# New orders of steps on five engines, in one fused kernel of two attention and two feed-forward layers

## The chip, the cores and the metric

The kernel runs as one program on the 8 cores of one Trainium2 chip. Each core works on its own eighth of the batch, with all the weights, and there is no traffic between cores. The metric is the device time in microseconds (us) of the slowest core.

## The reference

The input x and the context are each 64 x 64 x 256 (batch, rows, length) in float32. Four layers follow one another, each added to x:

```
x = x + gamma * attention1(layernorm(x), ctx, ctx)   # 8 heads of 8 rows, a softmax over 256 keys per query column
x = x + moe(layernorm(x))                            # 16 experts, best 4 of 16 per row, and a shared one; width 128
x = x + attention2(layernorm(x), ctx, ctx)           # projections 64x64 over the rows, 8 heads of 32 columns
x = x + bitffn(layernorm(x))                         # 704 wide; weights quantised to -1, 0, 1; activations to 8 bits
```

In attention1 queries, keys and values are the inputs themselves, cut into heads. In the last layer each weight matrix is scaled by the mean of its absolute values before it is rounded, and each activation row by its largest absolute value.

## The kernel before

A core has 8 batch entries and works on them in four *units* of two, so that a unit is a 128 x 256 tile (`xr`), with its context (`cx`). The work of a unit is cut into *steps*, and a step is named by the unit, a letter and a number: `1H4` is step 4 of stage H of unit 1. What each engine does is a list of such steps, written out by hand in `ORDER` (line 49). `run` (line 432) walks an engine's list in order and calls a handler for each step; an engine never takes a later step first. The semaphore waits are inside the handlers, so they go with a step wherever it stands. An order changes when things happen and never what is computed. A step of one name can have parts on several engines.

The letters that matter here:

- N, I, L on SP: the requests for inputs (xN0 is x, xN1 the context, 128 KB each), for constants (0I1: the projection weights of the second attention, in four small DMAs, after POOL has zeroed their place) and for weights. 0L0 to 0L8 are the gate and up weights in nine groups (the first 256 KB, the others 512); they go through four staging places, so from the fifth on each waits until POOL is done with the group four before. 0L9 is the down weights `wd` (2,176 KB), 0L10 and 0L11 the last layer's.
- U on ACT and POOL: a group of gate and up weights is split into a rounded high part (ACT, line 607) and the rest (POOL, line 571), which gives float32 precision from fast matmuls.
- A: the norm ahead of the first attention, and the split of its input and context into high and low parts. For units 1 to 3 the rows go out to DRAM (`send_rows`, line 439; step 1P0 and 1P1 of unit 1 are on ACT's own DMA queue) and come back in another layout (`fetch_rows`, line 451; 1P2, 2P0, 3P0). For unit 0 PE does it (O).
- K: the context transposed into `vpad`, the values. H: scores in two-bank score buffers (line 1195) and their maxima on DVE (line 870), eight steps a unit. M: the maxima transposed. X: the scores again, transposed, with the maxima taken off, and their exponentials on ACT (line 649). V: the weighted sums into `OD` (line 1251). G: `OD` is copied by ACT (line 659) and turned. F: the quotient on DVE (lines 902 to 905).
- R: norm and router. E, Y, T, Z: an expert pair, by gate and up matmuls (line 1300, 12 or 6 of them), tanh on ACT (line 686) and product on DVE (lines 947, 963), transposition (line 1308), and the down product (line 1320), which needs `wd` at its first use. J: the sum is added.
- C and D: the second attention and the last layer. C2 is the key and value projection (lines 1332, 1334), which ACT copies out (lines 726, 729). D24 is the transposition of the quantised hidden rows in two halves (line 1420), D25 the last product (line 1427) and its addition on DVE (line 1108). D13, D15, D28 and others are DVE's steps of it. Q and S are the last layer's weights: their absolute sums, clipping and rounding.
- W on PE: a *filler*, a matmul of ones with ones whose result nobody reads. It only keeps PE busy. The numbers of fillers have no meaning, except that W0 waits for the ones (unit 0) or the head sums (unit 3), and 3W20 for the second half of the hidden rows:

```python
                if u > 0 and k == 20:
                    pe.wait_ge(hc_ready.sem, hc_ready.at(u, 1))
                idle = Y[:, 3 * P:4 * P] if u == 0 else OD[:, 0:P]
                pe.matmul(idle, ones[:, :], ones[:, :], start=True, stop=True)
```

Each score buffer has a queue of users in PE's order (`score_buffers`, line 113). There are three buffers until unit 0's first expert, and then two. A step that takes a buffer first waits until the user before has been read (`score_turn`, line 1147):

```python
                before = score_user[(u, stage, k)][1]
                if RING and before is not None:
                    for sem, value in score_read(*before):
                        pe.wait_ge(sem, value)
```

So a changed order on PE also changes which step waits for which reader.

## Time and profile before

| what | value |
|---|---|
| median of 3 runs | 224.69 us (224.58 to 224.95) |
| the profiled execution | 224.76 us, span 222.9 us on core 4 |
| spans of the eight cores | 218.3 to 222.9 us |
| PE, DVE, ACT, POOL busy | 194.0, 163.8, 112.8, 38.5 us |
| ACT busy from 120 to 140 us | 7.78 us |
| POOL's subtraction for a full weight group (L571) | 2,243 ns mean |
| DVE's maxima of a score buffer (L870) | 1,219 ns mean |
| DVE idle just before the first reciprocal (L902, at 48.76 us) | 0.24 us |
| longest idle of PE from 110 to 160 us (L1177, at 117.74 us) | 0.69 us |
| fillers in PE's order | 24 in unit 0, 24 in unit 3 |

### The profile page before, as it was taken

How to read it: one execution, taken by the hardware profiler on the slowest of the kernel's cores; microseconds unless marked ns; L12 is line 12 of the kernel's file. 1: busy time of each engine (PE TensorE's matmuls, PEld its weight loads, DVE VectorE, ACT ScalarE, POOL GpSimd, SP SyncE). 2: the span in 40 equal slices, each digit the busy share in tenths (PEclk: the TensorE clock that was granted, in tenths of full speed). 3: DMA queues.
4: the chain of work that ended last, by engine and by line, in shares of the span. 5: the costliest groups of instructions: out<-in, count | busy, mean ns of one | idle time of the engine just before them, and what ended most of it. 6: DMA issues, size and time to landing. Idle time of an engine off the chain costs nothing.

```text
span 222.9 us, 3938 instructions; the slowest of 8 cores (218.3 to 222.9 us)
## 1 busy us (share of the span) xinstructions
PE 194.0 (87%) x1384; PEld 139.0 (62%) x1384; DVE 163.8 (73%) x447; ACT 112.8 (51%) x234; POOL 38.5 (17%) x43
## 2 busy tenths in 40 slices
...
GB/s 114 256 315 301 239 268 207 185 112 206 188 71 3 0 3 76 47 143 3 47 3 1 0 6 3 1 3 19 29 0 3 0 1 1 3 0 24 0 26 47
DMA packets 10139, 16.46 MB, mean 74 GB/s; under 512 B 2024, under 2 KB 7560, under 8 KB 9864
## 3 DMA queue, kind: packets, MB, share of 16 engines
...
q8 instruction: 11, 0.18, 0.3%
q14 instruction: 8, 0.07, 0.1%
...
## 4 chain that ended last, share of the span: by engine, by line
PE 58%; DVE 22%; DMA 6%; SPq 5%; issue 4%; ACT 3%; POOL 1%; ACTq 0%; DVEq 0%
PE GU L1300 19%; PE Y L1320 8%; PE OD L1251 7%; DVE mneg L870 5%; SPq L526 4%; DVE taken L902 3%; PE S L1227 3%; DMA proj<-in_w_proj 3%; PE GU L1308 2%; PE S L1195 2%; PE GU L1332 2%; DMA taken<-od_sb 2%; PE OD L1145 2%; PE Y L1145 2%; DVE late L1082 1%
## 5 line engine op out<-in xcount | busy, mean ns | idle before, releaser
L1300 PE MATMUL GU<-wgu_h,yT_split 128*128 128x512 f32 (+1 forms) x144 | 53.2, 419 | 0.3
L1320 PE MATMUL Y<-wd,work 128*128 128x256 f32 x136 | 35.1, 384 | 0.1
L870 DVE TENSOR_REDUCE mneg<-S 128x4 f32<-128x1024 f32 x27 | 32.2, 1219 | 3.4 <-PE S L1195 2.9
L649 ACT ACTIVATE E<-S 128x1024 f32<-128x1024 f32 x30 | 29.7, 1026 | 7.8 <-PE S L1227 5.2
L1300 PEld LDWEIGHTS GU<-wgu_h,yT_split 128*128 128x128 f32 x144 | 27.6, 195 | 9.7 <-issue 2.2
L1300 PE MATMUL GU<-wgu_l,yT_split 128*128 128x512 f32 (+1 forms) x72 | 28.3, 393 | 0.0
L1320 PEld LDWEIGHTS Y<-wd,work 128*128 128x128 f32 x136 | 23.9, 190 | 4.1 <-issue 0.8
L686 ACT ACTIVATE work<-GU 128x256 f32<-128x256 f32 (+1 forms) x36 | 13.4, 373 | 24.4 <-PE GU L1300 24.4
L947 DVE SCALAR_TENSOR_TENSOR work<-work,GU 128x256 f32<-128x256 f32 (+1 forms) x36 | 14.5, 402 | 12.7 <-ACT work L686 12.4
L695 ACT COPY work<-GU 128x256 f32<-128x256 f32 (+1 forms) x36 | 12.9, 362 | 21.2 <-PE GU L1308 20.8
L571 POOL TENSOR_TENSOR wgu_l<-late,wgu_h 128x1024 fp32r<-128x1024 f32 (+1 forms) x9 | 20.0, 2243 | 11.0 <-ACT wgu_h L607 10.9
L1251 PE MATMUL OD<-E,vpad 128*32 128x256 f32 x256 | 20.4, 447 | 0.0
L963 DVE SCALAR_TENSOR_TENSOR work<-work,cw,GU 128x128 f32<-128x128 f32 x64 | 19.3, 344 | 0.9
L562 POOL TENSOR_TENSOR c_rstd<-c_ve,mhalf 128x1 f32<-128x1 f32 x4 | 2.2, 547 | 77.9 <-DVE c_ve L838 77.9
L1300 PEld LDWEIGHTS GU<-wgu_l,yT_split 128*128 128x128 f32 x72 | 14.2, 198 | 1.7
L1308 PE MATMUL GU<-ident,work 128*128 128x128 f32 x68 | 13.9, 283 | 0.4 <-DVE work L963 0.2
L870 DVE TENSOR_REDUCE mneg<-GU 128x4 f32<-128x1024 f32 x5 | 6.1, 1218 | 9.8 <-PE S L1195 9.8
L1145 PE MATMUL Y<-ones 128*128 128x128 f32 x48 | 10.5, 360 | 2.0 <-DVE ones L788 2.0
L1195 PE MATMUL S<-aug 24*128 24x256 f32 x108 | 9.8, 377 | 2.8 <-DVE taken L903 1.4
L1251 PEld LDWEIGHTS OD<-E,vpad 128*32 128x32 f32 x256 | 7.5, 121 | 6.9 <-issue 3.6
L1308 PEld LDWEIGHTS GU<-ident,work 128*128 128x128 f32 x68 | 8.6, 142 | 5.1 <-DVE work L963 1.4
L1227 PE MATMUL S<-aug 26*128 26x256 f32 (+1 forms) x120 | 10.6, 370 | 0.6 <-DVE yT_split L889 0.3
...
## 6 DMA issues: line engine op xcount, KB each, us to landing
...
wd<-in_w_d SPq DMA_DIRECT2D x1, 2176.0 KB, 13.1
...
late<-in_w SPq DMA_DIRECT2D x1, 1408.0 KB, 8.0
...
```

The source lines that it names most:

```text
L571: pool.tensor_tensor(wgu_l[:, group(k)], stage_at[k % 4][:, 0:n], wgu_h[:, group(k)].bitcast(F32), ALU.subtract).then_inc(split_l.sem, 1)
L649: act.activation(E[m % 2][:, g0:g0 + 2, :, :].rearrange("p a b c -> p a (b c)"), score_buffer(u, "X", k)[:, :, :], ACT.Exp, scale=float(DH ...
L870: dve.tensor_reduce(dst, score_buffer(u, "H", k)[:, :, :].rearrange("p v (c l) -> p v c l", c=2), AX.X, ALU.max, negate=True).then_inc(s1_ ...
L947: dve.scalar_tensor_tensor(g1[m % 2][:, 0:gates], th[m % 2][:, 0:gates], 1.0, GU[m % 2][:, 0:gates], ALU.add, ALU.mult).then_inc(g1_ready. ...
L963: ins = dve.scalar_tensor_tensor(h[m % 2][:, i * P:(i + 1) * P], g1[m % 2][:, i * P:(i + 1) * P], cw[u % 2][:, e:e + 1], GU[m % 2][:, (2 + ...
L1145: pe.matmul(idle, ones[:, :], ones[:, :], start=True, stop=True)
L1195: ins = pe.matmul(dst[i][:, v, c * L:(c + 1) * L], qaug[u % 2][r, s, c * P:(c + 1) * P], kaug[u % 2][r, s, :], start=True, stop=True)
L1227: ins = pe.matmul(dst[i][:, v, c * L:(c + 1) * L], kaug[u % 2][r, s, c * P:(c + 1) * P], qaug[u % 2][r, s, :], start=True, stop=(u > 0))
L1251: ins = pe.matmul(OD[32 * g:32 * g + 32, half], vpad[u % 2][:, c, at:at + 32], E[m % 2][:, g, c, :], start=(s == 0 and c == 0), stop=(s % ...
L1300: ins = pe.matmul(GU[m % 2][:, 0:width], b[:, c, :], a[:, at:at + width], start=(i == 0), stop=(i == len(parts) - 1))
L1308: ins = pe.transpose(GU[m % 2][:, i * P:(i + 1) * P], h[m % 2][:, i * P:(i + 1) * P], ident[:, :])
L1320: ins = pe.matmul(Y[:, 0:L], hT[m % 3][:, i * P:(i + 1) * P], wd[:, e, :], start=(e == 0), stop=(e == NX - 1))
```

## The change

All five orders are new. The steps are the same in number and kind, apart from the fillers: 19 in place of 24 in unit 0, 15 in place of 24 in unit 3, at other places and under other numbers. Nothing outside `ORDER` is changed. In words:

- SP: 3N1 comes third, 1N1 later; 0L2 after 0L4, so that seven 128 KB tiles and 0L0 are ahead of 0I1 (before: five tiles and 0L2, 0L0, 0L1). 0L9 is behind 1M0, the maxima of unit 1.
- POOL: 0I1 ahead of 0A0, 0U0 ahead of 0I2 (the zeroing of `kmask` and `v1`, which DVE's 0I3 waits for), 3A0 ahead of 0U3, 3D2 ahead of 2D17.
- ACT: 0U0 ahead of 0O0, 0K0 after it; 1P1 behind 1C2, 1A3, 0U2 and 0U3; 0Q1 ahead of 0E0; 0Q3 to 0Q5 in unit 1's experts.
- DVE: 0A3 ahead of 0I0; 0I3 ahead of 1A2; 0I5 and 1A3 behind the first maxima; 2A2 and 2A1 ahead of 0M0; 0Q0 behind 1H6; 0R4 ahead of 1M0; 0Q3 to 0Q5 behind 0Y6; 1D25 straight after 3D8.
- PE: 0O0 and 0O1 ahead of 0K0; both 0C2 and 1C2 between 0H0 and 0H2; the filler ahead of 0G0 gone, two behind it, none in 1H4 to 1H6 where there were seven; in unit 3's end 2D25 stands behind 3W20, and two fillers in place of ten stand between them and 3D24.

The diff, cut to the start and the end of the long orders:

```diff
 ORDER = {
     "SP": """
-    0N0 0N1 1N1 2N0 0L2 1N0 0L0 0L1 0I1 0L3 2N1 0L9 0L4 3N0 0L6 0L5 0L7 0L8 2A2 2A3 0I0 3N1 2P0 0L10 0L11 1M0
-    3A2 2M0 3A3 1G0 3P0 2G0 3M0 3G0 0D25 1D25 2D25 3D25
+    0N0 0N1 3N1 2N0 0L0 1N1 1N0 2N1 0I1 3N0 0L1 0L3 0L4 0L2 0L5 0L6 2A2 0L7 2A3 0L8 0I0 2P0 0L10 0L11 1M0 0L9 2M0
+    3A2 3A3 1G0 3P0 2G0 3M0 3G0 0D25 1D25 2D25 3D25
     "POOL": """
-    0I0 0A0 0I1 0I2 1A0 0I3 2A0 0U0 0U1 0U2 0U3 0U4 0U5 0U6 0U7 0U8 3A0 0R0 0C0 1R0 2R0 0D2 1C0 0D17 3R0 2C0 1D2
-    2D2 1D17 3C0 2D17 3D2 3D17
+    0I0 0I1 0A0 0U0 0I2 1A0 0U1 0U2 0I3 2A0 3A0 0U3 0U4 0U5 0U6 0U7 0U8 0R0 0C0 1R0 2R0 0D2 1C0 0D17 3R0 2C0 1D2 2D2
+    1D17 3C0 3D2 2D17 3D17
     "ACT": """
-    0A2 0A3 0K0 0O0 1A2 0U0 0U1 1A3 0U2 1P0 0C2 1P1 0U3 1C2 2A2 1K0 1P2 0U4 0X0 0X1 2A3 0X2 0X3 0U5 0X4 0X5 0X6
-    0U6 0X7 0U7 0G0 0U8 3A2 2K0 0R2 0R3 0Q0 0E0 0Q1 0E1 1X0 1X1 0T0 0T1 1X2 1X3 0E2 1X4 1X5 0E3 0T2 0Q3 0T3 0E4
+    0A2 0A3 0U0 0O0 1A2 0K0 1P0 0C2 0U1 1C2 1A3 0U2 0U3 1P1 0U4 2A2 0U5 1K0 1P2 2A3 0X0 0X1 0X2 0X3 0X4 0X5 0X6 0U6
+    0X7 0U7 0G0 0U8 2K0 3A2 0R2 0R3 0Q0 0Q1 0E0 0E1 1X0 1X1 0T0 1X2 1X3 0E2 0T1 1X4 1X5 0E3 0T2 3A3 0E4 0T3 0E5 0T4
...
     "DVE": """
-    0A0 0I1 0A1 0A2 0I0 0A3 0I4 0O1 1A0 1A2 0I3 0I5 1A1 0H0 1A3 0H1 2A0 0H2 0H3 0H4 0H5 0H6 0H7 0I2 2A2 0M0 2A1 3A0
-    2A3 1H0 1H1 1H2 1H3 0F0 0Q0 0R0 1H4 1H5 0R1 1H6 1H7 0R2 1M0 0R4 2H0 2H1 3A2 0R5 0E0 0R6 0Y0 0E1 0Y1 0S0 0Q3 0E2
+    0A0 0I1 0A1 0A2 0A3 0I0 0I4 0O1 1A0 0I3 1A2 0H0 0H1 1A1 2A0 0I5 0H2 0H3 1A3 0H4 0H5 0H6 0H7 2A2 2A1 0M0 3A0 0I2
+    2A3 1H0 1H1 1H2 1H3 0F0 0R0 1H4 1H5 0R1 1H6 0Q0 1H7 0R2 0R4 1M0 3A2 0R5 2H0 2H1 0R6 0E0 0Y0 0E1 3A1 0Y1 0S0 0E2
...
-    3D0 3D3 3D4 3D5 3D7 3D8 1D23 3D6 3D9 1D25 2D23 3D13 3D15 3D16 3D28 3D18 3D19 3D21 3D22 3D26 3D27 2D25 3D17 3D20
-    3D23 3D25
+    2D13 1D22 1D26 2D16 1D27 2D14 2D15 3C4 2D17 2D28 2D18 1D20 2D19 0D25 2D21 3C6 2D22 3C7 2D26 2D27 3C10 3D0 1D23
+    3D3 3D4 3D5 3D7 3D8 1D25 2D20 3D6 3D9 3D13 3D15 3D16 2D23 3D28 3D18 3D19 3D21 3D22 3D26 3D27 2D25 3D17 3D20 3D23
+    3D25
     "PE": """
-    0K0 0W0 0W1 0O0 0O1 0H0 0C2 0H2 1C2 0H4 0H6 1K0 0W2 0W3 0W4 0W5 0M0 0W6 0X0 0W7 0W8 0W9 0W10 0X2 0V0 0X4 0V1 0X6
-    0W11 0V2 1H0 0V3 1H2 0W12 0G0 0W13 2K0 0W14 1H4 0W15 0W16 0W17 0W18 0W19 0W20 1H6 0W21 0R1 0R3 1M0 2H0 0E0 0E1
-    1X0 0T0 0W22 0W23 0S0 0T1 1X2 1V0 0E2 1X4 0E3 0T2 0Z0 2H2 0Z1 0E4 2H4 0T3 0Z2 0E5 2H6 0Z3 0T4 1V1 0E6 2M0 1V2
+    0O0 0O1 0K0 0W0 0H0 0C2 1C2 0W42 0H2 0H4 0H6 0W3 1K0 0W35 0W30 0W5 0W4 0M0 0W46 0W37 0X0 0W32 0W36 0W43 0W39 0X2
+    0V0 0X4 0V1 0X6 0W33 0V2 1H0 0V3 1H2 0G0 0W31 0W40 2K0 1H4 1H6 0R1 0R3 1M0 2H0 0E0 0E1 1X0 0W41 0W38 0T0 0W20
+    0S0 0T1 1X2 0E2 1V0 1X4 0E3 0T2 0Z0 2H2 0E4 0Z1 2H4 0T3 0Z2 0E5 2H6 0T4 1V1 0E6 2M0 0Z3 1X6 0T5 0Z4 1V2 1V3 2X0
...
-    1D14 3Z4 3T7 3Z5 3T8 3Z6 3Z7 3Z8 2D11 2D12 3W0 3W1 3C3 2D14 3C4 3W2 3W3 3W4 3W5 0D25 3C6 3C7 3C9 3C8 1D24 3W6
-    2D24 3W7 1D25 3W8 3D11 3D12 3D14 2D25 3W9 3W10 3W11 3W12 3W13 3W20 3W21 3W22 3W23 3W24 3W25 3W26 3W27 3W28 3W29
-    3D24 3D25
+    3T8 3Z6 3Z7 3Z8 2D11 3W0 2D12 3C3 2D14 3C4 0D25 3W34 3C6 3W31 3W42 3C7 3C9 3C8 1D24 3W36 2D24 1D25 3W33 3D11
+    3W40 3W30 3D12 3D14 3W39 3W41 3W20 3W37 3W38 2D25 3W32 3W35 3D24 3D25
```

## Rows read from the trace of the kernel before

**Rows 1.** The view of all cores: span, mean granted TensorE clock.

```profile
core 1: 218.3 us, clock 0.930
...
core 4: 222.9 us, clock 0.916
```

**Rows 2.** Stretches, core 4: each engine's busy us (x count), then granted clock, DMA share, GB/s.

```profile
35.00:40.00 5.00, 5.00 (x60) 2.61 (x52) 0.00 (x0) 4.02 (x5) 2.36 (x1) 0.50 1.05 233
...
160.00:180.00 20.00, 19.54 (x102) 15.32 (x100) 16.19 (x56) 9.37 (x28) 1.09 (x2) 1.00 0.00 1
```

**Rows 3.** The chain that ended last: start us, us, engine, tile, line, count.

```profile
59.42 4.14 PE GU L1300 x12
...
104.71 2.30 PE GU L1300 x12
```

**Rows 4.** ACT's copy of the first head sums, core 4, from its timeline.

```profile
45.46 0.58 ACT L659 COPY od_sb<-OD 128x512 f32<-128x512 f32 x1 [1.40 <-PE OD L1251]
```

**Rows 5.** The same copy on core 1, from its timeline.

```profile
42.01 0.59 ACT L659 COPY od_sb<-OD 128x512 f32<-128x512 f32 x1 [0.26 <-PE OD L1251]
```

**Rows 6.** Timeline, PE, first 35 us.

```profile
14.26 2.04 PE L1332 MATMUL GU<-cx,proj 128*128 128x256 f32 x4 [2.29 <-DMA proj<-in_w_proj]
```

**Rows 7.** Timeline, ACT and its DMA queue, first 35 us.

```profile
10.61 0.62 ACT L607 CAST wgu_h<-late 128x512 fp32r<-128x512 f32 x1 [0.18 <-DMA late<-in_w_gu]
...
17.64 0.38 ACTq L444 DMA_DIRECT2D rows<-xs  x1
...
26.52 2.16 ACTq L459 DMA_DIRECT2D aug<-rows  x4
...
31.05 1.94 ACT L649 ACTIVATE E<-S 128x1024 f32<-128x1024 f32 x2 [1.28 <-PE S L1235]
```

**Rows 8.** The page, part 2: GB/s in 40 slices of the span.

```profile
GB/s 114 256 315 301 239 268 207 185 112 206 188 71 3 0 3 76 47 143 3 47 3 1 0 6 3 1 3 19 29 0 3 0 1 1 3 0 24 0 26 47
```

**Rows 9.** Timeline, POOL, first 60 us.

```profile
5.32 1.09 POOL L552 MEMSET kmask<- 128x1024 f32 x1
...
7.74 0.54 POOL L553 MEMSET v<- 128x528 f32 x1
```

**Rows 10.** Timeline, DVE, first 35 us: start, us, instruction, idle before and releaser.

```profile
14.40 1.21 DVE L870 TENSOR_REDUCE mneg<-S 128x4 f32<-128x1024 f32 x1
...
26.61 1.22 DVE L870 TENSOR_REDUCE mneg<-S 128x4 f32<-128x1024 f32 x1
```

**Rows 11.** DMA issues: out<-in, queue, count, KB each, median us to landing.

```profile
wd<-in_w_d SPq DMA_DIRECT2D x1, 2176.0 KB, 13.1
...
late<-in_w SPq DMA_DIRECT2D x1, 1408.0 KB, 8.0
...
rows<-xs SPq DMA_DIRECT2D x4, 128.0 KB, 4.7
...
rows<-xs ACTq DMA_DIRECT2D x2, 128.0 KB, 8.8
```

**Rows 12.** Timeline, PE, 34 to 75 us.

```profile
46.05 0.80 PE L1145 MATMUL Y<-ones 128*128 128x128 f32 x2
...
71.42 0.60 PE L1320 MATMUL Y<-wd,work 128*128 128x256 f32 x2
```

**Rows 13.** Timeline, SP's DMA queue, first 60 us.

```profile
59.17 1.25 SPq L466 DMA_DIRECT2D aug<-mT  x2
```

**Rows 14.** Timeline, PE, 196 to 223 us.

```profile
212.11 0.46 PE L1410 MATMUL S<-w1q,late 128*128 128x352 bf16 x2 [0.81 <-DVE xr L1108]
...
214.84 3.62 PE L1145 MATMUL OD<-ones 128*128 128x128 f32 x30
218.29 0.62 PE L1420 MATMUL S<-ident_bf,late 128*128 128x128 bf16 x6
```

**Rows 15.** Timeline, DVE, 184 to 223 us.

```profile
216.99 0.33 DVE L1036 TENSOR_SCALAR late<-late 128x320 bf16<-128x320 f32 x1
...
218.69 0.21 DVE L1103 TENSOR_SCALAR rs<-rs,wmean 128x1 f32<-128x1 f32 x1
```

More of the change, by code:

```diff
@@ new lines @@
+    0E6 1X6 1X7 0T5 1G0 2X0 0T6 2X1 0E7 0E8 2X2 2X3 0T7 0T8 2X4 2X5 2X6 2X7 0C3 1R2 1R3 0C5 2G0 1E0 0C6 1E1 1T0 1E2
+    1T1 2C2 1E3 1T2 0Q3 3K0 1T3 1E4 1E5 0Q4 1T4 1T5 1E6 2R2 1E7 1T6 0Q5 1E8 1T7 2R3 0D11 2E0 0D12 0D14 1T8 2E1 2T0
+    3X0 3X1 2E2 0D16 2T1 3X2 3X3 2T2 2E3 3X4 3X5 2T3 3X6 3X7 1C3 2E4 2E5 3G0 0D28 1C5 2T4 2T5 1C6 2E6 3C2 2T6 2E7
+    2E8 3R2 2T7 3R3 2T8 3E0 3E1 3T0 3T1 3E2 3E3 3T2 0D24 3E4 2C3 3T3 3T4 3E5 2C5 3E6 2C6 3T5 1D11 3T6 3E7 3E8 1D12
+    1D14 3T7 3T8 1D16 1D28 2D11 2D12 3C3 2D14 2D16 2D28 3C5 3C6 1D24 2D24 3D11 3D12 3D14 3D16 3D28 3D24
```

31 lines of the change are left out of this document (12 added, 19 removed).

## The prediction

> **What bounds the kernel now.** I read the view of all cores first. Core 4 spans 222.9 us with a mean granted clock of 0.916, core 1 spans 218.3 us at 0.930 [rows 1]; the time is that of the slowest core. Then I read the stretches of core 4. From 160 to 180 us PE is busy 19.54 of 20 us at full clock, so the middle of the kernel is bound by TensorE. From 35 to 40 us it is busy all the time too, but at a granted clock of 0.50 [rows 2], the level of 1.2 GHz. What the low level costs stands in the chain that ended last: twelve gate/up matmuls took 4.14 us when they ran low and 2.30 us when they ran at full [rows 3]. The lead of core 1 over core 4 arises there: ACT copies the first head sums at 45.46 us on core 4 and at 42.01 us on core 1 [rows 4, 5]; these 3.45 us are most of the 4.6 us between the spans. So there are three parts: a start until about 46 us that waits for loads, maxima and a slow PE; a middle in which PE is full; and a tail after 196 us of short dependent steps. The change has 14 fewer fillers (48 to 34) and the same other steps, so the middle can only move by new or removed waits. The sum is made against the profiled execution, 224.76 us (span 222.9), which is 0.07 above the median of 224.69.
>
> **Start: loads.** Before, unit 0's scores for the second slot wait behind its key/value projection, which waits until 14.26 us for the projection weights, 2.29 us of PE idle [rows 6]. Ahead of them SP had asked for five 128 KB tiles and 1,280 KB of gate/up weights (1,920 KB). After, it has asked for seven tiles and 256 KB, 1,152 KB. Gate/up group 0 landed just before ACT took it at 10.61 us [rows 7] with 1,408 KB asked for up to and with it, and the second and third of the page's 5.57 us slices moved 256 and 315 GB/s [rows 8]; 768 KB less is 2.5 to 3.1 us. I take the projection weights at 11.6 us. Group 0 itself now has 768 KB up to and with it instead of 1,408, so about 7.9 us.
>
> **Start: the maxima on DVE.** POOL now does group 0's subtraction ahead of four memsets, and DVE waits for these before the first maximum. Group 0 is cast at 7.9 to 8.5, subtracted until 9.7 (half of POOL's 2.24 us for a full group, in the table ahead), the memsets take 2.96 us [rows 9]: ready at 12.7. With 0.8 us of small DVE work the first maximum starts at 13.4 instead of 14.40 [rows 10]. The second one follows directly (15.7), then 2.4 us of norm and setup work, and slots 2 and 3 start at 18.1, when PE has done both projections, by 17.5, even at the low clock. Slots 4 and 5 wait for ACT's two key copies (2.2 us each, the second done at about 20.0), and run 21.0 to 23.3; 6 and 7 end at 25.6. Before, the last one ended at 27.83 [rows 10]. That is 2.2 us, and the two copies that DVE did ahead of the maxima's transposition save another 0.3.
>
> **Start: what is late next.** ACT. Its second send of unit 1's rows, before at 17.64, stands now behind a key copy, one input cast and two weight casts: 22.4 us. Unit 1's fetch, four issues of 2.16 us together, waits until these rows have landed, and the first exponential is queued behind it [rows 7]. Rows of 128 KB took 4.7 us on SP's queue and 8.8 on ACT's, while the down weights stood in the same DMA engines [rows 11]. Those are out of the way now, so I take 4.5 us. The last send is issued at about 23.0, landed at 27.5, the fetch is over at 29.7, and the first exponential starts at 30.1 instead of 31.05 [rows 7]. Bounds: with 8.8 us it starts at 34.4, a loss of 3.3; where the landing hides, PE sets the start at 28.5, a gain of 2.5. I take a gain of **1.0 us**.
>
> **First quotients.** The filler ahead of the turn of the head sums (0.80 us, started as the sums were ready) [rows 12] goes; DVE was idle for only 0.24 us ahead of the first reciprocal (the table ahead), so only **0.2 us** comes out of it. The seven fillers further on lie in a wait of PE for DVE and free nothing. The memset that DVE moves only changes places inside the chain of maxima of unit 1. Nothing there.
>
> **Down weights asked for late.** Before, asked for at 9.46 us, they landed 13.1 us later [rows 11], long before the first use at 71.42 us [rows 12]. Now they are behind the maxima of unit 1, whose two issues began at 59.17 and took 1.25 us [rows 13]; these begin 0.3 to 0.6 us later, as DVE does the router's step first. So the request goes out at about 60.8 on the clock of the kernel before (both ends move with the shift of the start). The price: 1,408 KB took 8.0 us from issue to landing at a time when nothing else was asked for ahead of it [rows 11]. If all of that grew with size it would be 12.4 us for 2,176; if only the 768 KB more are paid, at the 301 to 315 GB/s of two full slices [rows 8], 10.6. That is a landing at 71.4 to 73.2, by the old 13.1 at 73.9; the use stands at 71.42. Lower end: no wait. I take 11.3 us, nearer the second as nothing else is asked for then: 72.1, **0.7 us lost**, and not hidden, as PE takes its work in order and is full behind it. The third weight load of the last block is also asked for later (its memset is behind a maximum), and ACT now reads it before the first expert's tanh; it should land at about 61.9, ACT is through at 63.6, and DVE comes to that expert at 63.8: hidden, but with nothing to spare; 1 us more would show in full.
> The Trainium skill (DMA: Bandwidth & Descriptors, "Anatomy of one DMA") gives a DMA about 2.0 us and its bytes at 436 GB/s, for the path of the software queue. By that the down weights would take 7.1 us, land at 67.9, and the 0.7 us would not be lost: 222.1 in place of 222.8.
>
> **Middle.** DVE's first weight clipping (1.85 us) and ACT's first rounding (1.5) go from unit 0's experts to a later stretch in which ACT is busy 7.78 of 20 us (the table ahead). No stall of PE stood before them, so nothing comes back. The transposition of unit 3's context, which PE waited 0.69 us for (the table ahead), comes a step earlier. The many grouped pairs on DVE change no sum. I take **0.2 us gained**, between -1 and +1.
>
> **Tail.** In unit 3's last step 15 fillers, 30 records, run from 214.84 to 218.46 [rows 14]. The last of the second half's quantised rows is ready at 217.32 [rows 15], the first half's 0.66 us before, but their transposes start at 218.29 [rows 14]. After, PE has three fillers (0.24 us each), unit 2's down product (0.92), and two fillers behind the wait for the same hidden half at 214.4: done at 216.5, ahead of both. The first half is turned at 216.7, the second at 217.35; ACT's copy of it ends at 218.3, where before it ended at 219.56; the product's second half ends 0.7 us on, at 219.0. The scale on DVE is ready at 218.9 [rows 15], so it does not bind first, but no more than this is to be had. Before, the last DVE step started at 220.26: 1.25 us. DVE also closes unit 1 before two small steps, and PE's first product of unit 3, which waited 0.81 us for that [rows 14], starts 0.35 sooner; two column steps enter the chain for 0.25. Together **1.3 us gained**, with 0.6 and 1.8 as ends.
>
> **Sum.** 1.0 + 0.2 - 0.7 + 0.2 + 1.3 = 2.0 us. 224.76 - 2.0 = 222.8, or 222.7 against the median.
>
> **Rivals.**
> Clock lost (slower). The stretch between the first quotients and the experts loses seven of its fillers, the start some more. On core 4 the first dozen of the experts' matmuls ran low already, the later ones at full [rows 3]. If the clock rises only after 24 more of them, each dozen costs 1.84 us: 3.7 less the 2.0 gained, 226.4; with half of it 224.6. The sign turns at 2.0 / 1.84 x 12, 13 matmuls more at the low level. For it: the low level at the experts' start is there already. Against it: those fillers did not keep the clock up either.
> The Trainium skill (TensorE: Matmul & The Clock Gate, Part 1) says that the throttled state is the default and activity releases it, which speaks for this rival. The row of 35 to 40 us, full and still low [rows 2], shows that activity did not do so at once.
> Clock gained. The work before 20 us is denser, and a slowest core whose clock rises as on core 1 has up to 3.45 us more [rows 4, 5]: 219.3; half is 221.0. Against it: the slowest of eight is taken.
> ACT held by the rows. The 8.8 us above make the start lose 3.3 in place of gaining 1.0: 227.1.
> Down weights at the price of 13.1 us: 1.8 more, 224.5, no difference.
> Only the tail works: the start's gain ends in the wait of ACT, 223.7.
>
> **Chances.** The forecast 0.50, its own range 221.8 to 223.6; clock gained 0.14; only the tail 0.10; down weights at full price 0.08; clock lost 0.12; ACT held 0.06. A difference within 0.2% (0.45 us) can hardly be told from none here. Faster is the first three, 0.74; same is 0.08; slower 0.18. The range 220.0 to 225.6 leaves out the far parts of both clock cases and ACT held, under 0.2.
>
> **What would show it.** Right: the projection matmuls start near 11.6 us; the last maximum of unit 0 ends near 25.6; the first exponential at about 30, with an idle ACT ahead of it that a DMA ends; PE waits up to 1 us for the down weights before their first product; the last transposes start at about 216.7 less the shift, with no fillers between them and the quantised rows. Wrong: a projection still near 14 us, a gap of several us ahead of the first exponential or the first down product, a low granted clock beyond the experts' first matmuls, or an ending in which the scale on DVE comes last by far.

## The result, and the profile after

| | before | after |
|---|---|---|
| median | 224.61 us (224.46 to 224.95, 5 runs) | 215.98 us (213.75 to 216.84, 5 runs) |
| ratio | | 0.9593, 95% interval 0.9553 to 0.9633 |
| profiled execution, spans of the cores | 218.3 to 222.9 us | 208.6 to 211.8 us |
| mean over all cores and executions: span, granted clock | 220.6 us, 0.933 | 210.9 us, 0.946 |

The change takes 8.6 us off the slowest core; 2.0 were forecast, and 215.98 lies below the range (220.0 to 225.6). In the last row, before is the mean over the executions of it that stood beside all the experiments below. In some executions one die's cores run at a lower granted clock and longer; the ratios and all mean spans and mean clocks in this document leave these out. The profiled execution of the kernel after is the fastest of its five (213.75 us), so the marks below show 11.1 us between the two profiles where the medians show 8.6.

Line numbers of the kernel after are smaller by 2 than those of before, as its lists of orders are shorter (in the experiments by 1 or 2). The slowest core in its profile is core 7. The view of all cores, which answers to [rows 1]:

```profile
core 6: 208.6 us, clock 0.967
core 7: 211.8 us, clock 0.944
```

The timeline of core 7 up to the head sums and at the down weights (start us, us, instruction, idle before and releaser), which answers to [rows 5 to 7, 10, 12, 13]:

```profile
11.17 1.13 PE L1330 MATMUL GU<-cx,proj 128*128 128x256 f32 x4
...
12.96 1.22 DVE L868 TENSOR_REDUCE mneg<-S 128x4 f32<-128x1024 f32 x1
...
23.32 1.21 DVE L868 TENSOR_REDUCE mneg<-S 128x4 f32<-128x1024 f32 x1
...
20.00 0.38 ACTq L442 DMA_DIRECT2D rows<-xs  x1
...
20.94 1.99 ACT L605 CAST wgu_h<-late 128x1024 fp32r<-128x1024 f32 x2
...
24.48 1.05 ACT L605 CAST wgu_h<-late 128x1024 fp32r<-128x1024 f32 x1 [1.24 <-DMA late<-in_w_gu]
...
25.81 1.96 ACTq L457 DMA_DIRECT2D aug<-rows  x4
...
28.17 1.93 ACT L647 ACTIVATE E<-S 128x1024 f32<-128x1024 f32 x2
...
40.09 0.59 ACT L657 COPY od_sb<-OD 128x512 f32<-128x512 f32 x1 [0.26 <-PE OD L1249]
...
54.92 0.46 SPq L478 DMA_DIRECT2D wd<-in_w_d  x1
...
65.88 0.60 PE L1318 MATMUL Y<-wd,work 128*128 128x256 f32 x2
```

The projection no longer waits for its weights. The last maximum ends at 24.53 us (before 27.83), the first exponential starts at 28.17 (31.05), the first head sums are copied at 40.09 (45.46). The first down product has no wait ahead of it.

The DMA issues of that core, which answer to [rows 11] (KB each, median us to landing):

```profile
wd<-in_w_d SPq DMA_DIRECT2D x1, 2176.0 KB, 9.0
...
bias_b<-in_bias SPq DMA_DIRECT2D x1, 8.0 KB, 5.1
```

Four stretches of core 7 (busy us of PE, PEld, DVE, ACT, POOL, then granted clock, DMA share, GB/s), beside two of core 4 before that were not shown. First before:

```profile
12.00:16.00 4.00, 1.74 (x4) 1.50 (x5) 3.70 (x13) 2.40 (x3) 1.65 (x2) 0.59 1.06 320
16.00:20.00 4.00, 2.38 (x14) 1.77 (x14) 3.82 (x6) 2.67 (x7) 2.10 (x3) 0.50 0.96 318
```

and after:

```profile
12.00:16.00 4.00, 2.52 (x20) 2.08 (x18) 3.61 (x10) 2.41 (x7) 0.64 (x2) 1.00 0.99 278
16.00:20.00 4.00, 1.15 (x19) 0.74 (x18) 3.76 (x9) 3.45 (x9) 2.43 (x1) 1.00 0.62 229
...
35.00:40.00 5.00, 3.89 (x70) 2.03 (x62) 2.12 (x2) 4.70 (x5) 1.95 (x1) 1.00 0.74 241
160.00:180.00 20.00, 19.84 (x119) 15.58 (x119) 15.32 (x56) 7.25 (x21) 1.15 (x2) 1.00 0.00 1
```

Before, core 4 fell to the low level (1.2 GHz) between 12 and 16 us, and it was there from 35 to 40 us too [rows 2]; after, core 7 is at 2.4 GHz in these stretches, low between them (0.50 from 24 to 32 us) and low again ahead of and in the first experts (0.50 from 50 to 58 us). The other cores agree: from 16 to 20 us they were granted 0.50 to 0.93 before and 0.85 to 1.00 after, and from 28 to 32 us all eight had 0.50 before, while six of eight have 1.00 after. From the first exponential to the first head sums core 7 takes 11.92 us, where core 4 took 14.41; the means of the eight cores are 10.3 and 12.8.

Where the 11.1 us between the two profiled slowest cores lie, by marks that both timelines have. The last column is the gain between the means of all eight cores:

| stretch | before | after | gained | gained, all cores |
|---|---|---|---|---|
| to the first head sums copied | 45.46 | 40.09 | 5.4 | 5.0 |
| from there to unit 0's first expert on PE | 13.89 | 13.65 | 0.2 | -0.2 |
| to the first down product | 12.07 | 12.14 | -0.1 | -0.3 |
| to 3J0 (end of the last experts) | 125.45 | 121.62 | 3.8 | 3.8 |
| to the last addition on DVE | 23.39 | 21.64 | 1.8 | 1.8 |

The marks of the last two rows, 3J0 and the last addition, on core 4 before and then on core 7 after:

```profile
196.87 0.41 DVE L970 TENSOR_TENSOR xr<-xr,Y 128x256 f32<-128x256 f32 x1
...
220.26 0.48 DVE L1108 SCALAR_TENSOR_TENSOR xr<-S,rs,xr 128x256 f32<-128x256 f32 x1 [1.36 <-PE S L1427]
```

```profile
187.50 0.42 DVE L968 TENSOR_TENSOR xr<-xr,Y 128x256 f32<-128x256 f32 x1
...
209.14 0.48 DVE L1106 SCALAR_TENSOR_TENSOR xr<-S,rs,xr 128x256 f32<-128x256 f32 x1 [0.20 <-PE S L1425]
```

### The profile page after: what moved, and what is told of

The parts are those of the page before. It is cut to its first block, busy times and chain, and to the rows that moved or that the text cites. A ratio compares the mean times of both kernels' runs of the same rounds, so it can differ in the third digit from the quotient of the medians.

```text
span 211.8 us, 3884 instructions; the slowest of 8 cores (208.6 to 211.8 us)
## 1 busy us (share of the span) xinstructions
PE 183.8 (87%) x1356; PEld 134.0 (63%) x1356; DVE 163.4 (77%) x447; ACT 112.8 (53%) x234; POOL 38.8 (18%) x43
## 4 chain that ended last, share of the span: by engine, by line
PE 65%; DVE 19%; ACT 6%; issue 4%; DMA 2%; POOL 2%; SPq 1%; ACTq 0%; DVEq 0%
PE GU L1298 23%; PE Y L1318 12%; PE OD L1249 7%; DVE mneg L868 5%; PE GU L1306 4%; PE S L1225 4%; DMA late<-in_w_gu 2%; PE S L1193 2%; PE S L1348 1%; ACT E L647 1%; ACT kmask L727 1%; PE Y L1143 1%; DVE late L1080 1%; ACT wgu_h L605 1%; PE S L1367 1%
## 5 line engine op out<-in xcount | busy, mean ns | idle before, releaser
L1298 PE MATMUL GU<-wgu_h,yT_split 128*128 128x512 f32 (+1 forms) x144 | 53.8, 423 | 0.6 <-ACT work L693 0.5
L1318 PE MATMUL Y<-wd,work 128*128 128x256 f32 x136 | 34.4, 380 | 0.0
L868 DVE TENSOR_REDUCE mneg<-S 128x4 f32<-128x1024 f32 x26 | 31.0, 1217 | 0.6 <-PE GU L1193 0.3
L684 ACT ACTIVATE work<-GU 128x256 f32<-128x256 f32 (+1 forms) x36 | 13.4, 375 | 29.2 <-PE GU L1298 29.1
L1249 PE MATMUL OD<-E,vpad 128*32 128x256 f32 x256 | 17.8, 406 | 1.1 <-ACT E L647 1.1
L1193 PE MATMUL S<-aug 24*128 24x256 f32 x104 | 8.6, 347 | 6.0 <-ACT kmask L727 2.7
L868 DVE TENSOR_REDUCE mneg<-GU 128x4 f32<-128x1024 f32 x6 | 7.3, 1218 | 7.7 <-PE S L1193 7.7
L1193 PEld LDWEIGHTS S<-aug 24*128 24x128 f32 x104 | 5.2, 197 | 10.4 <-ACT kmask L727 2.9
L605 ACT CAST wgu_h<-late 128x1024 fp32r<-128x1024 f32 (+1 forms) x9 | 8.8, 997 | 3.4 <-DMA late<-in_w_gu 3.4
```

Of the source, the lines that this page charges most:

```text
L684: act.activation(th[m % 2][:, 0:gates], GU[m % 2][:, 0:gates], ACT.Tanh, scale=0.5)\
L868: dve.tensor_reduce(dst, score_buffer(u, "H", k)[:, :, :].rearrange("p v (c l) -> p v c l", c=2), AX.X, ALU.max, negate=True).then_inc(s1_ ...
L1193: ins = pe.matmul(dst[i][:, v, c * L:(c + 1) * L], qaug[u % 2][r, s, c * P:(c + 1) * P], kaug[u % 2][r, s, :], start=True, stop=True)
L1249: ins = pe.matmul(OD[32 * g:32 * g + 32, half], vpad[u % 2][:, c, at:at + 32], E[m % 2][:, g, c, :], start=(s == 0 and c == 0), stop=(s % ...
L1298: ins = pe.matmul(GU[m % 2][:, 0:width], b[:, c, :], a[:, at:at + width], start=(i == 0), stop=(i == len(parts) - 1))
L1318: ins = pe.matmul(Y[:, 0:L], hT[m % 3][:, i * P:(i + 1) * P], wd[:, e, :], start=(e == 0), stop=(e == NX - 1))
```

## Experiments: the three parts, one at a time

The new orders are put in by stretch, all engines together where a part needs it. The start ends with 2K0 on PE (so the fillers around 0G0 belong to it), with the 0U8 behind 0G0 on ACT, with 1H3 on DVE and, but for 0L9 and 2M0, with 2P0 on SP; the tail begins with 2D11 on PE and 3J0 on DVE. The diffs show one engine's lines.

**e_start**, the new start alone:

```diff
 PE
-0K0 0W0 0W1 0O0 0O1 0H0 0C2 0H2 1C2
+0O0 0O1 0K0 0W0 0H0 0C2 1C2 0W42 0H2
...
 SP
-0L10 0L11 1M0 3A2
+0L10 0L11 1M0 0L9 3A2
```

> The new orders only as far as the first head sums (on every engine, with the fillers up to there), and the down weights asked for behind the maxima of unit 1; from there on the old orders. Theory (three parts that add up): the first maxima end 3.3 us sooner and the first head sums are copied at about 40 us instead of 45.5 on the slowest core, and all of that reaches the end: 219 to 220.5 us. Rival (the start only makes PE wait later, and the middle gives the gain): the head sums come sooner but PE waits for the down weights or the exponentials of unit 1, and the time stays above 222.

Measured: 221.65 us, ratio 0.9883 (0.9843 to 0.9923), between the ranges of the theory and of its rival. Mean span of the cores 216.6, 4.0 less than before; mean clock 0.956 against 0.933.

**e_middle**, the new orders from there to the last 3Z, down weights early as before:

```diff
 DVE
-1J0 0D28 1C0 2E3 2Y3 2E4 2Y4 1C1 1C4 2E5 2Y5
+1J0 2E2 2Y2 1C0 2E3 2Y3 1C1 2E4 2Y4 2E5 2Y5 1C4
```

> The old orders until the first head sums and from the sum of unit 3's experts on, the new ones between them, with their fillers; the down weights asked for early, as before. Theory (the middle has a gain of its own): from the first down product to the sum of unit 3's experts 3 to 3.8 us less than before, the time 221 to 222 us. Rival (the middle was faster only because it began earlier, with the start's loads behind it): within 0.5 us of before.

Measured: 222.44 us, ratio 0.9913 (0.9887 to 0.9939); mean span 2.5 less, mean clock 0.918. From the first down product to 3J0 it takes 121.8 us, as in the full change (121.6).

**e_tail**, the new orders from there on:

```diff
 PE
-3D12 3D14 2D25 3W9 3W10 3W11 3W12 3W13 3W20 3W21
+3D12 3D14 3W39 3W41 3W20 3W37 3W38 2D25 3W32 3W35
```

> The old orders everywhere but in the last part: PE's from the transposition of unit 2's quantised rows in the last layer on, DVE's from the sum of unit 3's experts on and POOL's last steps are new, with their fillers. Theory: 1.75 us between the sum of unit 3's experts and the last addition, so 222.8 to 223.2 us; the transpositions of unit 3's hidden rows start with the quantised rows. Rival (the tail is bound by DVE's scale and gives less): under 1 us.

Measured: 223.23 us, ratio 0.9945 (0.9922 to 0.9969). From 3J0 to the end 21.6 us against 23.4.

What follows: start 3.0, middle 2.2, tail 1.4 us on the slowest core, 6.6 of the 8.6. By mean spans 4.0, 2.5 and 1.4, 7.9 of 9.7. The rest shows only together: middle and tail are worth 5.7 us of mean span behind the new start and 3.9 behind the old one. Part of it lies between the first head sums and the first down product. By the means of all eight cores of the profiles, this stretch takes 25.5 us before and 26.4 with the new middle alone, at a mean granted clock of 0.84 and 0.75; behind the new start it takes 25.8 us with the old middle and 25.9 with the new one (0.87 and 0.79). So the new middle pays 0.9 us there behind the old start and 0.1 behind the new. Why, and where the rest lies, was not isolated.

## Experiments: the down weights' request

**wd_late_only**, the kernel before with that request alone moved:

```diff
 SP
-2N1 0L9 0L4
+2N1 0L4
...
-0L10 0L11 1M0 3A2
+0L10 0L11 1M0 0L9 3A2
```

> The kernel before with one step of SP's order moved: the down weights are asked for behind the maxima of unit 1. Theory (the late request only pays for the new orders, whose first steps stand behind later loads; in the old ones the start waits for the projection weights, which are asked for ahead of it): within 0.5 us of before, 224.2 to 225.0, with the weights landing about 9 us after the request, by 70 us, ahead of their use at 71.4. Rival (the late request frees the loads for everyone): 1.5 us or more faster. Prediction's term: 0.7 us slower by a wait for the landing.

Measured: 226.75 us, ratio 1.0130 (1.0079 to 1.0181), slower; the theory (within 0.5 us) and the rival both fell. Its core 1 from 12 to 16 us:

```profile
12.00:16.00 4.00, 2.05 (x16) 1.58 (x16) 3.63 (x14) 1.81 (x3) 1.65 (x2) 1.00 0.30 101
```

The room is there, 101 GB/s where the same core moved 352 before, and the requests behind do not fill it: they wait for POOL, DVE and ACT, whose orders are old. Unit 1's rows do land sooner:

```profile
rows<-xs ACTq DMA_DIRECT2D x2, 128.0 KB, 2.1
```

That is 2.1 us in place of 8.0 to 8.9, and yet the first exponential still starts at 30.0 to 31.8 us (29.8 to 31.1 before): in the old orders it does not wait for these rows. That explains no gain. It does not explain a loss of 2 to 3 us on the slowest core (0.7 us by mean spans, and the six executions spread from 224.96 to 228.46); PE waits 0.4 us for the down weights, and the rest stays open.

**e_start_wd_early** and **after_wd_early**, the new start and the whole change with the request early:

```diff
 SP
-0I1 3N0 0L1 0L3 0L4
+0I1 3N0 0L1 0L9 0L3 0L4
```

> As the run before, but the down weights are asked for where the old order had them in relation to their neighbours, among the first gate and up groups. Theory (the start's gain comes from the order of the scores and not from the late request): within 0.7 us of that run. Rival (the late request is what frees the loads and the rows of unit 1): the rows land 7 to 9 us after their request instead of about 4, ACT takes the first exponential at 31 us or later, and 2 to 4 us of the start's gain are lost.

> The kernel after with the down weights asked for among the first gate and up groups again. Theory (DVE's split of unit 2's context, ahead of the maxima's copy, waits for ACT, and ACT for a weight group that is behind the down weights in the DMA engines): as with the start alone, the maxima's copy comes 6 us later than in the kernel after and the time is 222 to 224 us. Rival (the rest of the new orders takes the delay up): under 219.

Measured: 228.97 us, ratio 1.0183 (1.0139 to 1.0226), and 223.19 us, ratio 0.9953 (0.9928 to 0.9978). So within the new orders the late request is worth 7.2 us (7.3 in the start alone, where the rival had said 2 to 4), most of the whole gain. The second run's theory named the queue of waits and its range held. The timeline of after_wd_early, core 4, shows it:

```profile
8.36 0.43 SPq L478 DMA_DIRECT2D wd<-in_w_d  x1
8.83 21.34 SPq L476 DMA_DIRECT2D late<-in_w_gu  x5
...
26.35 1.04 ACT L605 CAST wgu_h<-late 128x1024 fp32r<-128x1024 f32 x1 [5.94 <-DMA late<-in_w_gu]
26.35 0.38 ACTq L442 DMA_DIRECT2D rows<-xs  x1
...
29.95 1.13 DVE L852 TENSOR_TENSOR xs<-cx,xs 128x256 fp32r<-128x256 f32 x1 [4.11 <-ACT xs L620]
...
33.57 1.94 ACT L647 ACTIVATE E<-S 128x1024 f32<-128x1024 f32 x2 [0.21 <-PE S L1233]
```

The weight groups land behind the down weights. ACT waits 5.94 us for 0L2's at 0U2. Its cast 2A2 is queued behind that, DVE's 2A2 needs this cast, and 0M0 stands behind it on DVE: the exponentials start at 33.6 us in place of 28.2, though the last maximum ends at 25.3, nearly as early as in the change. Unit 1's second send stands behind the same wait (26.35 us in place of 20.00), so its rows are late as well, and ACT is done with their fetch and a cast only at 33.4. In the old orders 0L2 is the first weight group that SP asks for, ahead of the down weights, and DVE's 2A2 found its cast done.

**after_wd_mid** and **after_wd_consts**, the change with the request somewhat earlier, behind the last gate and up group or behind the small constants:

```diff
 SP
-0L8 0I0 2P0 0L10 0L11 1M0 0L9
+0L8 0L9 0I0 2P0 0L10 0L11 1M0
...
 SP
-0L8 0I0 2P0 0L10 0L11 1M0 0L9
+0L8 0I0 0L9 2P0 0L10 0L11 1M0
```

> The changed kernel (215.98) with the request for the down weights behind the last group of gate and up weights (0L8), ahead of the last layer's, instead of behind 1M0. With it right behind 0L1 the time was 223.19. Theory A (what the late request frees is the way of the gate and up weight groups and of the rows of units 1 to 3 in the first 30 us; behind 0L8 is late enough): 215.2 to 216.8. Rival B (it must also be clear of the rows of unit 2 and the head maxima of unit 1): 217.5 to 221.

> The changed kernel (215.98) with the request for the down weights behind the three small constants (0I0: gamma_b, gw, bias_b), ahead of unit 2's rows and the last layer's weights. Behind 0L8, three requests earlier, it gave 220.28, where DVE's first reciprocal waited 7.53 us for bias_b, landing at 48.42 us behind the down weights. Theory A (that wait is the whole difference): no wait for a constant at the first reciprocal, 215.0 to 216.8. Rival B (the down weights must also be clear of the rows of unit 2 or the od rows): 217.5 to 220.

Measured: 220.28 us, ratio 0.9817 (0.9772 to 0.9862), and 222.13 us, ratio 0.9873 (0.9841 to 0.9905). The first, core 6, timeline and DMA issues:

```profile
32.64 0.67 SPq L478 DMA_DIRECT2D wd<-in_w_d  x1
...
48.42 1.76 DVE L900 RECIPROCAL taken<-S 128x256 f32<-128x256 f32 x1 [7.53 <-DMA bias_b<-in_bias]
```

```profile
bias_b<-in_bias SPq DMA_DIRECT2D x1, 8.0 KB, 14.1
```

Eight kilobytes asked for behind the down weights take 14.1 us instead of 5.1, and DVE's first reciprocal, whose head sums were copied at 37.7 us, waits for them. That agrees with the Trainium skill (DMA: Bandwidth & Descriptors, "Queues, rings and completion order"), by which each DMA engine takes the descriptors of a ring in their order.

With the constants ahead, core 6 of after_wd_consts has no such wait, and others in its place:

```profile
57.89 0.80 PE L1193 MATMUL S<-aug 24*128 24x256 f32 x8 [3.17 <-DMA aug<-rows]
...
61.07 1.38 ACT L698 ACTIVATE w1q<-late 128x1408 bf16<-128x1408 f32 x1 [7.77 <-DMA late<-in_w]
...
66.22 0.33 PE L1306 MATMUL GU<-ident,work 128*128 128x128 f32 x1 [2.98 <-DVE work L954]
```

```profile
wd<-in_w_d SPq DMA_DIRECT2D x1, 2176.0 KB, 18.1
...
late<-in_w SPq DMA_DIRECT2D x1, 1408.0 KB, 15.2
```

Unit 2's rows and the last layer's weights now land late, ACT's 0Q1 waits for the latter ahead of the first tanh, and PE waits behind ACT. Theory A fell both times (about 216 expected), and B has the right cause, though the second time lies above its numbers. Of the four places tried, the three ahead of these copies each make a consumer wait, and only behind 1M0 does the trace show nobody waiting behind the down weights.

## Experiments: which orders of the start need each other

**start_sp** and **start_engines**, SP's new start with the other engines' old one, and the reverse (down weights late in both):

```diff
 SP
-0N0 0N1 1N1 2N0 0L2 1N0 0L0 0L1 0I1 0L3 2N1
+0N0 0N1 3N1 2N0 0L0 1N1 1N0 2N1 0I1 3N0 0L1 0L3 0L4 0L2
...
 ACT
-0A2 0A3 0K0 0O0 1A2 0U0 0U1 1A3 0U2 1P0 0C2 1P1 0U3 1C2
+0A2 0A3 0U0 0O0 1A2 0K0 1P0 0C2 0U1 1C2 1A3 0U2 0U3 1P1
```

> The kernel before, with SP's start order of the changed kernel alone (inputs and weight groups in the new order, the down weights behind 1M0); every other engine as before. Theory A (the start's gain is in what the engines do once the copies come in another order; SP's order only makes room for it): no gain of its own, 224.3 to 227, as the late down weights alone gave 226.75; last maximum of unit 0 ends within 0.7 us of the before's 25.4 to 27.8. Theory B (the order of the copies carries the start's gain): 221 to 223, last maximum at 24.5 to 25.5.

> The kernel before, with the start orders of the changed kernel on PE, ACT, DVE and POOL and the down weights behind 1M0; SP's order of inputs and weight groups as before. Theory A (engines' orders carry the start's gain, given the late down weights): 221 to 222.7, as all of the start's new orders gave 221.65, with the last maximum at 24.3 to 25.5 and the first exponential by 29.5. Theory B (the order of the copies carries it): 224 or more, with the last maximum or the first exponential no earlier than before (25.4 to 27.8; 31.05).

Measured: 237.04 us, ratio 1.0529 (1.0494 to 1.0563), and 230.23 us, ratio 1.0255 (1.0211 to 1.0300); with both, 221.65. I had expected the second to carry the gain; neither half does. The timeline of start_sp, core 4:

```profile
9.01 21.98 SPq L477 DMA_DIRECT2D late<-in_w_gu  x6
...
27.16 1.04 ACT L606 CAST wgu_h<-late 128x1024 fp32r<-128x1024 f32 x1 [10.60 <-DMA late<-in_w_gu]
...
30.65 2.07 PE L1331 MATMUL GU<-cx,proj 128*128 128x256 f32 x4 [11.65 <-ACT kmask L728]
```

ACT's old order has 0U2 ahead of the key copy 0C2. SP's new order asks for 0L2 behind 0L4, which waits until POOL has split group 0. So ACT waits 10.6 us for a weight group that nothing needs yet, and PE waits 11.65 us for the copy queued behind. In start_engines, core 1, the reverse:

```profile
32.45 1.04 ACT L606 CAST wgu_h<-late 128x1024 fp32r<-128x1024 f32 x1 [6.60 <-DMA late<-in_w_gu]
```

ACT's new order wants group 0 early, and the old SP order brings it behind 0L2 and five tiles: 4.4 us. The larger wait, 6.6 us, is 0U5's for group 5. ACT's new order has it ahead of the first exponentials, and the old SP order asks for it behind 0L6, which waits for POOL; the first exponential starts at 35.1 us there.

**start_sp_l2**, start_sp with one request moved, and **start_less_dve**, e_start with DVE's old order:

```diff
 SP
-0L1 0L3 0L4 0L2 0L5
+0L1 0L2 0L3 0L4 0L5
...
 DVE
-0A3 0I0 0I4 0O1 1A0 0I3 1A2 0H0 0H1 1A1 2A0 0I5 0H2 0H3 1A3 0H4
+0I0 0A3 0I4 0O1 1A0 1A2 0I3 0I5 1A1 0H0 1A3 0H1 2A0 0H2 0H3 0H4
```

> The kernel of start_sp (237.04) with one request moved: 0L2 straight behind 0L1 instead of behind 0L4. In start_sp ACT waited 10.6 us for 0L2's weights at 0U2, and PE 11.65 us at 1C2 for the copies queued behind it. Theory A (that one queue is the whole loss: the request stands behind 0L3 and 0L4, of which 0L4 waits for POOL's first split): the 10.6 us wait is under 2 us and the time 225 to 228. Rival B (other steps of the old engine orders do not fit the new order of copies either): 231 or more.

> The kernel of e_start (new start orders on all engines, 221.65) with DVE's start order as before. Theory A (DVE's maxima come sooner only because DVE's own steps 0I5, 1A2 and 1A3 stand behind the first maxima): 223 to 225. Rival B (the maxima wait for PE's scores and these for ACT's copies, so DVE's order is worth little): 221 to 222.5. Rival C (DVE's old order holds back a step that the others' new order needs): over 226.

Measured: 226.23 us, ratio 1.0066 (1.0042 to 1.0091): one request behind a waiting one was 10.8 of the 12 us, and what is left is near the late down weights alone (226.75). And 225.44 us, ratio 1.0008 (0.9973 to 1.0043), between the ranges of A and C: without DVE's part the start's gain is gone. The timeline of start_less_dve, core 2, has DVE's 1A3 between the first two maxima, waiting for a cast that ACT's new order has later:

```profile
14.05 1.22 DVE L869 TENSOR_REDUCE mneg<-S 128x4 f32<-128x1024 f32 x1
19.65 0.42 DVE L853 TENSOR_TENSOR xs<-xn,xs 128x256 fp32r<-128x256 f32 x1 [4.38 <-ACT xs L623]
```

Neither SP's order alone nor the others' without SP's or without DVE's gives the gain; ACT's, PE's and POOL's orders were not taken out one by one. As far as tested, it is the lining up.

## Experiments: the middle and the tail

**mid_z**, **mid_first**, **mid_second**, **mid_last**: before with six down products of units 0 and 1 later on PE; with the new orders from behind 2K0 to 1E0; from 1E0 on to 3J0; from 2E0 on to 3J0.

```diff
 PE
-0E3 0T2 0Z0 2H2 0Z1 0E4
+0E3 0T2 0Z0 2H2 0E4 0Z1
...
 ACT
-1E0 0Q4 1E1 0C6 1T0 0Q5
+1E0 0C6 1E1 1T0 1E2 1T1
...
 PE
-2E4 2T3 2Z1 3V1 3X6 2E5 1C3 3V2 3V3 2Z2 2T4 1C4 2E6 2Z3 2Z4
+2E4 2T3 3V1 3X6 2E5 1C3 3V2 3V3 1C4 2T4 2T5 2Z1 2Z2 2Z3 1C6
```

> The kernel before with six steps of PE's order moved: the down products 1, 3, 5 and 6 of unit 0 and 0 and 1 of unit 1 come one to seven steps later, where the new order has them. Theory (part of the middle's gain is hidden in PE's busy time: a down product whose input ACT has not yet copied holds its weight load): 0.7 to 1.3 us faster, and the idle of the weight loads ahead of the down products is less by about as much. Rival (order on PE alone changes nothing as PE is full): within 0.3 us of before.

> The kernel before with the new orders on PE, ACT, DVE and POOL from unit 0's quotients to unit 1's first expert (1E0) only. Theory A (the changed kernel's gain of 1.7 us from the first down product to the first 0J0 is made here): 0Z0 to 0J0 24.7 us against 26.4, and 223.0 to 224.1. Rival B (the gain from 1E0 on is all of the middle's, as the whole middle gave 2.2 us and the part behind 1E0 2.3): 224.3 to 225.1.

> The kernel before with new orders on PE, ACT, DVE and POOL from unit 1's first expert to the sum of unit 3's experts only. Theory (the middle's 3.6 us lie about evenly): 1.5 to 2.2 us faster. Rival (they lie in unit 0's experts and the quotients): under 0.7.

> The kernel before with the new orders on PE, ACT, DVE and POOL from unit 2's first expert (2E0) to unit 3's last down product only. The new orders from 1E0 on were worth 2.3 us. By their marks (1.4 us gained between 124 and 152 us, 1.1 us between 171 and 197 us), theory A: the parts add up, and this one gives 1.0 to 2.2 us, 222.8 to 224.0, with 2J0 to 3J0 24.4 to 25.0 us against 25.8. Rival B (the gain needs unit 1's new order before it): 224.4 to 225.2.

Measured: 225.01 (ratio 1.0034, 1.0008 to 1.0061), 224.34 (0.9998, 0.9982 to 1.0014), 222.35 (0.9913, 0.9882 to 0.9944) and 223.18 us (0.9934, 0.9913 to 0.9956). mid_z, expected 0.7 to 1.3 us faster, is slightly slower. The gain of the medians lies behind 1E0, and most of it behind 2E0 (0.66 against 0.87%, with intervals that overlap). mid_first does shorten the way from the first down product to 0J0 by 1.7 us (24.69 against 26.43), but the median does not move; its mean clock is 0.918 against 0.933.

The timelines of all eight cores show where it goes. From the first down product to 3J0 every core takes 125.4 to 125.5 us before, 123.9 to 124.1 in mid_first, 123.1 to 123.2 in mid_second and 121.8 in e_middle. So the parts add up there, 1.5 and 2.3 of 3.7 us. But mid_first, like e_middle, takes longer from the first head sums to the first down product, 26.5 us against 25.5, at a mean granted clock of 0.75 against 0.84. That eats 1.0 of its 1.5 us, and it is why the whole middle gives 2.2 us as a run and 3.8 by the marks.

What is gained is only in part idle time of PE: in the stretch of 3.8 us its idle gaps shrink from 2.9 to 1.5 us, and PE is busy 122.6 and then 120.2 us with the same steps. What moves with it in the costliest groups of the page is the idle time of the weight loads (the number behind the last bar). Before:

```profile
L1300 PEld LDWEIGHTS GU<-wgu_h,yT_split 128*128 128x128 f32 x144 | 27.6, 195 | 9.7 <-issue 2.2
L1320 PEld LDWEIGHTS Y<-wd,work 128*128 128x128 f32 x136 | 23.9, 190 | 4.1 <-issue 0.8
```

after:

```profile
L1298 PEld LDWEIGHTS GU<-wgu_h,yT_split 128*128 128x128 f32 x144 | 27.6, 196 | 7.6 <-issue 0.8
L1318 PEld LDWEIGHTS Y<-wd,work 128*128 128x128 f32 x136 | 24.0, 191 | 2.6
```

mid_last, mid_first and mid_z (two lines), in this order:

```profile
L1299 PEld LDWEIGHTS GU<-wgu_h,yT_split 128*128 128x128 f32 x144 | 27.4, 195 | 7.4 <-issue 1.1
```

```profile
L1298 PEld LDWEIGHTS GU<-wgu_h,yT_split 128*128 128x128 f32 x144 | 27.6, 195 | 9.6 <-issue 2.0
```

```profile
L1299 PEld LDWEIGHTS GU<-wgu_h,yT_split 128*128 128x128 f32 x144 | 27.4, 194 | 10.0 <-issue 2.2
...
L1319 PEld LDWEIGHTS Y<-wd,work 128*128 128x128 f32 x136 | 24.0, 191 | 3.0 <-issue 0.4
```

The loads of the gate and up weights wait 9.7, 9.6 and 10.0 us in the kernels whose median does not gain, 7.6 and 7.4 in those whose median does. These waits are longer than all idle gaps of PE, so for most of them PE counts as busy. That they are the cause is not shown. The down weights' loads speak against reading every such wait as time to win: in mid_z theirs fell from 4.1 to 3.0 us, as its theory said, and from the first down product to 3J0 it takes 0.4 us more. Which moved step makes the gain was not singled out.

**tail_fillers**, before with ten fillers less:

```diff
 PE
-2D25 3W9 3W10 3W11 3W12 3W13 3W20
+2D25 3W20
...
-3W24 3W25 3W26 3W27 3W28 3W29 3D24
+3W24 3D24
```

> The kernel before without ten of its twenty-four fillers of unit 3: 3W9 to 3W13 ahead of 3W20, and 3W25 to 3W29 ahead of 3D24. Nothing else changes. The new end orders alone gave 223.23 against 224.61. Theory A (the tail's gain is the fillers that stood between the last hidden rows and their transposition): 222.8 to 223.8. Rival B (the gain is the place of the last products and additions, and the fillers are hidden behind DVE): 224.2 to 224.9. Rival C (the fillers held the clock up and without them the end runs slower): over 225.

Measured: 223.92 us, ratio 0.9951 (0.9931 to 0.9971), 1.1 us of the tail's 1.4 (0.1 above theory A's range; B and C fell). Core 5, PE:

```profile
215.69 1.38 PE L1143 MATMUL OD<-ones 128*128 128x128 f32 x10
217.59 0.34 PE L1418 MATMUL S<-ident_bf,late 128*128 128x128 bf16 x3 [0.51 <-DVE late L1034]
```

The transposes now wait for DVE and not behind fillers. The changed kernel has the same at its end, which answers to [rows 14, 15]:

```profile
206.76 0.34 PE L1418 MATMUL S<-ident_bf,late 128*128 128x128 bf16 x3
207.41 0.46 PE L1418 MATMUL S<-ident_bf,late 128*128 128x128 bf16 x3 [0.32 <-DVE late L1034]
```

**after_old_fillers**, the change with eight of the old fillers back around the first quotients:

```diff
 PE
-1H2 0G0 0W31 0W40 2K0 1H4 1H6 0R1
+1H2 0W12 0G0 0W31 0W40 2K0 1H4 0W15 0W16 0W17 0W18 0W19 0W21 1H6 0W22 0R1
```

> The changed kernel (215.98) with the kernel before's fillers around the first quotients put back: one ahead of 0G0, six ahead of 1H6 and one ahead of 0R1. A filler at full clock takes some 0.06 us on PE. Theory A (taking them out gave nothing, they stood in idle time of PE): 215.5 to 216.5. Rival B (they kept the clock up, so that leaving them out cost something): 214 to 215.4. Rival C (they held the scores of unit 1 and with them the quotients): 216.6 to 218.

Measured: 216.71 us, ratio 0.9630 (0.9599 to 0.9660), whose interval overlaps the change's; mean clock 0.951 against 0.946. From the first head sums to the first down product the eight cores take 26.4 us against 25.9, at a mean granted clock of 0.82 against 0.79. So here these fillers raise the clock of that stretch a little and save nothing; the 0.7 us of the medians, in C's range, is not clear of the noise. The 0.06 us that the expectation gives a filler is too small: at full clock fifteen took 3.62 us, 0.24 each [rows 14].

## Why the prediction was wrong, point by point

The sign and the three places were right; the size was off by 6.7 us, and the measured time lies 4.0 us below the range. Three terms of the sum failed: the start's, the down weights' and the middle's.

- **Loads**: right. The projection was put at 11.6 us and ran at 11.17, with no wait.
- **The maxima on DVE**: the mechanism right, too small. First at 12.96 us (13.4 said), last ended at 24.53 (25.6): 3.3 us where 2.2 stood. ACT's key copies came sooner than I had laid out.
- **What is late next, ACT**: this step failed. I held the exponentials until 30.1 us for unit 1's rows. The last send was put at 23.0 us, behind two weight casts on ACT. It went out at 20.4: the issues, though listed behind both casts, start at 20.00, ahead of the second cast at 20.94. The fetch, put at 27.5, was issued from 25.81 and over at 27.77, and the exponential ran at 28.17. By then ACT had waited 1.24 us for a weight group, so the trace does not say that the rows held it at all. The rival in which the rows hold ACT was priced at 34.4 us; after_wd_early shows about that, 33.6, though with another wait.
- **The start's term, 1.0 us**: this step failed by size, and it is the largest miss, as 5.4 us are gained on the slowest cores (5.0 by the means of all) and the start alone gives 3.0. The exponential comes 2.9 us sooner, for the two points above. The step from there to the head sums took 2.5 us less (2.5 by the means too), which the sum had at nothing without a reason: PE is back at 2.4 GHz in 35 to 40 us, and on six cores already from 28 to 32. I had it as a rival (clock gained, 0.14, up to 3.45 us) instead of in the sum. Its condition, denser work before 20 us, held by the count of PE's records from 12 to 20 us (18 before, 39 after); that this brought the clock back sooner is argued and was not tested by itself. The mean clock is 0.946 against 0.933.
- **First quotients, 0.2**: 0.2 by the marks of the slowest cores, -0.2 by the means of all eight; after_old_fillers finds the fillers worth nothing sure.
- **Down weights, -0.7**: this step failed, in sign. They landed in 9.0 us, not 11.3, asked for at 54.9, so at 63.9 against a use at 65.88. The estimate of 7.1 us from the Trainium skill (DMA: Bandwidth & Descriptors, "Anatomy of one DMA") says no wait either, though no run landed them so fast (8.1 to 18.1 us over all cores and runs). More to the point, I priced the move only by its own late end. What it frees I had in a half sentence of the row landings; it is worth 7.2 us within the new orders, and a loss of 2 to 3 us with the old.
- **Middle, 0.2**: this step failed by size, 3.8 us by the marks, 2.0 to 2.2 as runs. I read PE as full from its busy share [rows 2] and took "no stall of PE" for nothing to gain. The runs show that a stretch in which PE is busy 98% can lose 3% of its time by order alone. The 13.8 us of idle time ahead of the two costliest kinds of weight load were on the page; that they hold the gain is not shown.
- **Tail, 1.3**: right in mechanism and nearly in size, 1.8 by the marks and 1.4 as a run, 1.1 of it by ten fillers. The last transposes stood at 206.8 and 207.4 us, put at 216.7 and 217.35 less a shift of 9.4, so 207.3 and 208.0.
- **Clock lost** (slower, 0.12): not seen over the whole change. It was seen in part where eight fillers go (the prediction said seven): between the first head sums and the first down product the clock is 0.75 against 0.84 with the new middle and the old start, at a price of 0.9 to 1.0 us. In the change it is 0.79, and the stretch takes 25.9 us against 25.5 before; the new start with the old middle already takes 25.8.
